# Two heads stacked on the two partition halves in both attentions of an adaLN block

**Profile.** The page is one execution under the profiler, slowest core; times in us unless marked ns, Lnnn a source line. Parts: engine busy times, 40 slices in busy tenths (PEclk is TensorE's granted clock), DMA queues, the critical chain, the costliest instruction groups (busy, mean ns, idle before and its releaser), DMA issues.

```text
span 1944.9 us, 28911 instructions
## 1 busy us (share of the span) xinstructions
PE 1741.7 (90%) x10448; PEld 769.1 (40%) x10448; DVE 1447.3 (74%) x2804; ACT 1125.4 (58%) x1474; POOL 261.7 (13%) x284
## 2 busy tenths in 40 slices
PE   6878999999999898899999999999999863499991
PEld 2333444444444476122222222222222140388881
DVE  5897788888887277989999999999999041255556
ACT  2553566666666444067777777777777710478770
POOL 2333300000000121000000000000000027344441
PEclk8886999999999999589999999999999967799996
DMA  3379643232321565502222222222200238477767
GB/s 116 113 139 286 170 84 56 50 60 46 63 41 21 165 218 153 157 1 37 35 36 39 39 40 40 37 39 36 35 9 9 75 112 289 142 247 246 249 209 278
DMA packets 197215, 204.92 MB, mean 105 GB/s; under 512 B 93586, under 2 KB 154024, under 8 KB 193100
## 3 DMA queue, kind: packets, MB, share of 16 engines
q1 hardware_dynamic: 176332, 167.87, 35.6%
q0 software_dynamic: 8768, 28.98, 4.1%
q10 hardware_dynamic: 11976, 6.26, 1.4%
HBM read 128.12 MB, written 74.39 MB: 104 GB/s over the span
## 4 chain that ended last, share of the span: by engine, by line
PE 65%; DMA 8%; DVE 7%; issue 6%; POOL 5%; ACT 2%; SPq 1%; DVEq 0%; POOLq 0%; ACTq 0%
PE bank L953 20%; PE bank L1014 20%; PE bank L974 17%; DMA ys<-p_y,p_to 5%; DVE a_peak L891 3%; POOL xs L1593 3%; PE bank L977 1%; PE bank L956 1%; ACT a_prob L860 1%; DMA p_b<-b 1%; PE bank L2021 1%; POOL ys L1885 1%; PE bank L1347 1%; POOL p_rstd L341 1%; DMA a_V<-v 1%
## 5 line engine op out<-in xcount | busy, mean ns | idle before, releaser
L891 DVE TENSOR_REDUCE a_peak<-bank 128x1 f32<-128x512 f32 (+3 forms) x1792 | 1035.3, 628 | 152.8 <-PE bank L953 110.8
L860 ACT ACTIVATE a_prob<-bank 128x1024 f32<-128x1024 f32 (+3 forms) x896 | 794.5, 932 | 456.0 <-PE bank L974 291.3
L953 PE MATMUL bank<-a_K,a_Q 72*128 72x512 bf16 (+4 forms) x1792 | 609.4, 376 | 15.3 <-DVE bank L879 5.6
L974 PE MATMUL bank<-a_Q,a_K 74*128 74x512 bf16 (+4 forms) x1792 | 505.7, 358 | 11.4 <-issue 6.6
L1014 PE MATMUL bank<-a_prob,a_V 128*9 128x512 f32 (+4 forms) x3584 | 429.8, 551 | 0.7 <-ACT a_prob L860 0.7
L953 PEld LDWEIGHTS bank<-a_K,a_Q 72*128 72x128 bf16 (+1 forms) x1792 | 174.3, 98 | 516.0 <-DVE a_peak L891 329.2
L974 PEld LDWEIGHTS bank<-a_Q,a_K 74*128 74x128 bf16 (+1 forms) x1792 | 170.3, 98 | 154.6 <-ACT a_prob L860 34.4
L2021 PE MATMUL bank<-p_weights,p_hidden 128*128 128x512 f32 x368 | 133.7, 395 | 1.8 <-DVE p_hidden L1956 1.8
L1014 PEld LDWEIGHTS bank<-a_prob,a_V 128*9 128x9 f32 (+1 forms) x3584 | 55.9, 91 | 152.5 <-issue 135.0
L956 PE MATMUL bank<-mask_qk,ident 128*128 128x128 bf16 x512 | 115.3, 227 | 0.0
L1885 POOL DMA_INDIRECT ys<-p_y,p_to x92 | 94.4, 1026 | 141.0 <-DVE p_y L1964 125.4
(11 more groups left out here) (231 smaller groups left out, 1408.9 us busy)
## 6 DMA issues: line engine op xcount, KB each, us to landing
p_weights<-wcat SPq DMA_DIRECT2D x23, 1536.0 KB
a_Q<-q SPq DMA_DIRECT2D x96, 128.0 KB
q<-p_part SPq DMA_DIRECT2D x24, 384.0 KB, 3.2
a_Q<-q SPq DMA_DIRECT2D x144, 64.0 KB
a_K<-k SPq DMA_DIRECT2D x144, 64.0 KB
p_x<-in_L_attn_x SPq DMA_DIRECT2D x16, 512.0 KB, 6.0
wcat<-pre_cut POOLq DMA_DIRECT2D x8, 1024.0 KB, 6.2
p_pair<-ys SPq DMA_DIRECT2D x16, 512.0 KB, 10.5
```

Source lines behind the costliest of these rows:

```text
L860: act.activation(prob[s % 2][:, 2 * n:2 * n + 2, off:], scores[:, 2 * n:2 * n + 2, off:], ACT.Exp, scale=scale).then_inc(exp_done.sem, 1)
L891: dve.tensor_reduce(peak[:, j * QB + i, c:c + 1], look[:, bank_of[m], 0:n], AX.X, ALU.max).then_inc(look_read.sem, 1)
L953: mm = pe.matmul(look[:, bank_of[m], 0:n], Q[g][0:R, j, i * P:(i + 1) * P], K[g][0:R, j % JK, c * TILE:c * TILE + n], start=True, stop=not ...
L974: mm = pe.matmul(scores[:, j, off:], K[g][:, j % JK, kb * P:(kb + 1) * P], Q[g][:, j, t * TILE + off:(t + 1) * TILE], start=True, stop=not ...
```

**Starting point.**

| | before |
|---|---|
| median of 3 runs | 1941.67 us (1935.79 to 1948.28) |
| the profiled execution | 1946.78 us, span 1944.9 us |
| mean granted TensorE clock | 0.933 |
| TensorE (PE) busy | 1741.7 us, 90% of the span |
| weight loads (PEld) busy | 769.1 us, 40% |
| VectorE (DVE) busy | 1447.3 us, 74% |
| ScalarE (ACT) busy | 1125.4 us, 58% |

**Computes.**

```python
# first attention: 16 heads of width 16, 4 key-value heads, causal
scores = einsum('bqhd,bkhd->bhqk', q, k) * D ** -0.5
scores = where(causal, -inf, scores)
out = einsum('bhqk,bkhd->bqhd', softmax(scores), v)
# second attention: 16 heads, of which 8 features enter, full
scores = einsum('bhsk,bhtk->bhst', Q[..., :8], K) / sqrt(8)
ao = einsum('bhst,bhtv->bhsv', softmax(scores), V)
# then routing, and the two best of eight experts for each token
```

**Patch.** The four heads of a unit are put on two partition halves: heads 0 and 2 on partitions 0 to 63, heads 1 and 3 on 64 to 127. In the first attention the six pairs of parts are cut into two sets of three (48 rows each), which are two accumulated matmuls; the keys are there on both halves. In the second attention six pairs (48 rows) remain of the nine in one set. The looks use the first set alone, so in the first attention three pairs instead of six. The two heads of a pair of score banks are emitted one after the other on the two halves. A mask is now two matmuls of 64 columns with 64 contracted rows instead of one of 128 with 128. The looks go through the three banks in turn, two heads alternating. The loads of Q and K become 24 transfers for a unit, where there were 12 and 18. The diff, without counters that follow from it:

```diff
-        self.ident16 = ctx.enter_context(nc.sbuf_tensor("ident16", [P, P], BF16))
-        self.mask_kq = ctx.enter_context(nc.sbuf_tensor("mask_kq", [P, P], BF16))
-        self.mask_qk = ctx.enter_context(nc.sbuf_tensor("mask_qk", [P, P], BF16))
+        self.ident16 = ctx.enter_context(nc.sbuf_tensor("ident16", [P, HALF], BF16))
+        self.mask_kq = ctx.enter_context(nc.sbuf_tensor("mask_kq", [P, 2, P], BF16))
+        self.mask_qk = ctx.enter_context(nc.sbuf_tensor("mask_qk", [P, 2, P], BF16))
...
+        for r in range(2):
+            half = slice(r * HALF, (r + 1) * HALF)
+            pool.wait_ge(made, 5 + 5 * r)
+            pool.affine_select(out=pr.ident16[half], in_=pr.ident16[half], compare_op=ALU.not_equal, fill=1.0, base=0,
+                               pattern=[[-1, HALF]], channel_multiplier=1).then_inc(made, 1)
+            for x in range(2):
+                pool.affine_select(out=pr.mask_kq[half, x], in_=pr.mask_kq[half, x], compare_op=ALU.is_ge, fill=MASK,
+                                   base=x * HALF, pattern=[[-1, P]], channel_multiplier=1).then_inc(made, 1)
+                pool.affine_select(out=pr.mask_qk[half, x], in_=pr.mask_qk[half, x], compare_op=ALU.is_ge, fill=MASK,
+                                   base=-x * HALF, pattern=[[1, P]], channel_multiplier=-1).then_inc(made, 1)
+        pool.wait_ge(made, 15)
...
-    R = len(pairs) * width
-    JK = 1 if causal else HQ
+    SETS = 2 if causal else 1
+    EACH = len(SIX) // SETS
+    R = EACH * width
+    SL = HQ // 2
+    KL = 1 if causal else SL
...
-    looks = [(j, i, c) for j in range(HQ) for i in range(QB) for c in range(TPB)
+    looks = [(l, i, c, r) for l in range(SL) for i in range(QB) for c in range(TPB) for r in range(2)
              if not causal or c * TILE < (i + 1) * P]
...
     TURN = -1
-    uses = [0, 1, TURN] + list(range(2, NL))
-    bank_of = {m: n % 3 for n, m in enumerate(uses)}
-    if NL % 3 == 0:
-        bank_of[NL - 1] = 1
-
-    def before(m):
-
-        n = uses.index(m)
-        earlier = [w for w in uses[:n] if bank_of[w] == bank_of[m]]
-        return (earlier[-1], False) if earlier else ([w for w in uses if bank_of[w] == bank_of[m]][-1], True)
+    uses = []
+    for u in range(B * UPB):
+        uses += [(u, 0), (u, 1)] + ([(u - 1, TURN)] if u else []) + [(u, m) for m in range(2, NL)]
+    uses.append((B * UPB - 1, TURN))
+    place_of = {use: n for n, use in enumerate(uses)}
...
-    Q = [sb(f"Q{g}", [R + 2, HQ, S], BF16) for g in range(UPB)]
-    K = [sb(f"K{g}", [R + 2, JK, S], BF16) for g in range(UPB)]
-    V = [sb(f"V{g}", [P, JK, KB, width + 1] if causal else [P, KB, JK, width + 1]) for g in range(UPB)]
+    Q = [[sb(f"Q{g}{e}", [P, SL, S], BF16) for e in range(SETS)] for g in range(UPB)]
+    K = [[sb(f"K{g}{e}", [P, KL, S], BF16) for e in range(SETS)] for g in range(UPB)]
+    V = [sb(f"V{g}", [P, 1, KB, width + 1] if causal else [P, KB, HQ, width + 1]) for g in range(UPB)]
...
+    def look_bank(u, m):
+        return place_of[u, m] % 3
...
-        for n, (qi, ki) in enumerate(pairs):
-            rows = slice(n * width, (n + 1) * width)
-            for slot, of, part, heads in ((Q[g], q, qi, HQ), (K[g], k, ki, JK)):
-                feats = of[part, g * heads * width:(g + 1) * heads * width, tok]
-                sp.dma_start(slot[rows, :, :], feats.rearrange("(j d) t -> d j t", d=width)).then_inc(sem, 16)
+        for r in range(2):
+            for n, (qi, ki) in enumerate(SIX):
+                e, at = divmod(n, EACH)
+                rows = slice(r * HALF + at * width, r * HALF + (at + 1) * width)
+                feats = [of[part, g * heads * width:(g + 1) * heads * width, tok]
+                         for of, part, heads in ((q, qi, HQ), (k, ki, 1 if causal else HQ))]
+                sp.dma_start(Q[g][e][rows, :, :], feats[0].rearrange("(l r d) t -> r d l t", r=2, d=width)[r]).then_inc(sem, 16)
+                if causal:
+                    sp.dma_start(K[g][e][rows, 0, :], feats[1]).then_inc(sem, 16)
+                else:
+                    sp.dma_start(K[g][e][rows, :, :], feats[1].rearrange("(l r d) t -> r d l t", r=2, d=width)[r]).then_inc(sem, 16)
...
-                for r, part in ((R, top_hi[g]), (R + 1, top_lo[g])):
-                    sp.dma_start(Q[g][r:r + 1, :, :].rearrange("o j (i q) -> o (j i) q", q=P),
-                                 part[:]).then_inc(shift_in[g].sem, 16)
+                for r in range(2):
+                    for x, part in ((0, top_hi[g]), (1, top_lo[g])):
+                        row = r * HALF + R + x
+                        sp.dma_start(Q[g][-1][row:row + 1, :, :].rearrange("o l (i q) -> o (l i) q", q=P),
+                                     part[r * SL * QB:(r + 1) * SL * QB, :]).then_inc(shift_in[g].sem, 16)
...
+            def emptied(u, m):
+
+                n = place_of[u, m] - 3
+                if n >= 0:
+                    v, w = uses[n]
+                    if w == TURN:
+                        pe.wait_ge(rows_made.sem, rows_made.at(v, 2))
+                    else:
+                        pe.wait_ge(look_read.sem, look_read.at(v, w + 1))
+
             def look_for(b, g, first, last):
 
                 u = b * UPB + g
                 if first == 0:
                     pe.wait_ge(loaded[g].sem, loaded[g].at(b + 1, 0))
                 for m in range(first, last):
-                    j, i, c = looks[m]
+                    l, i, c, r = looks[m]
+                    at = look_bank(u, m)
                     n = min(TILE, (i + 1) * P - c * TILE) if causal else TILE
                     diag = causal and c == i * P // TILE
-                    use, last = before(m)
-                    v = u - 1 if last else u
-                    if use == TURN:
-                        pe.wait_ge(rows_made.sem, rows_made.at(u - 1, 2))
-                    else:
-                        pe.wait_ge(look_read.sem, look_read.at(v, use + 1))
-                    mm = pe.matmul(look[:, bank_of[m], 0:n], Q[g][0:R, j, i * P:(i + 1) * P],
-                                   K[g][0:R, j % JK, c * TILE:c * TILE + n], start=True, stop=not diag)
+                    emptied(u, m)
+                    rows, half = slice(r * HALF, r * HALF + R), slice(r * HALF, (r + 1) * HALF)
+                    mm = pe.matmul(look[:, at, 0:n], Q[g][0][rows, l, i * P:(i + 1) * P],
+                                   K[g][0][rows, l % KL, c * TILE:c * TILE + n], start=True, stop=not diag)
                     if diag:
-                        mm = pe.matmul(look[:, bank_of[m], n - P:n], pr.ident16[:], pr.mask_qk[:], start=False, stop=True)
+                        for x in range(2):
+                            cols = slice(n - P + x * HALF, n - HALF + x * HALF)
+                            mm = pe.matmul(look[:, at, cols], pr.mask_qk[half, x, :], pr.ident16[half, :],
+                                           start=False, stop=(x == 1))
                     mm.then_inc(look_done.sem, 1)
...
             def turn(b, g):
 
-                pe.wait_ge(topped.sem, topped.at(b * UPB + g, 1))
-                pe.transpose(look[0:HQ * QB, bank_of[TURN], 0:P], top[:], pr.ident[:]).then_inc(turned.sem, 1)
+                u = b * UPB + g
+                emptied(u, TURN)
+                pe.wait_ge(topped.sem, topped.at(u, 1))
+                pe.transpose(look[0:HQ * QB, look_bank(u, TURN), 0:P], top[:], pr.ident[:]).then_inc(turned.sem, 1)
 
             def score(b, g, s, n):
 
@@ -967,21 +974,31 @@
                 t, kb = steps[s]
                 off = max(0, kb * P - t * TILE) if causal else 0
                 diag = causal and kb * P >= t * TILE
+                items = (2 * n, 2 * n + 1)
                 if s == 0 and n == 0:
-                    pe.wait_ge(shift_in[g].sem, shift_in[g].at(b, 32))
-                pe.wait_ge(exp_done.sem, exp_done.at(u, 2 * s - 2 + n + 1))
-                for j in (2 * n, 2 * n + 1):
-                    mm = pe.matmul(scores[:, j, off:], K[g][:, j % JK, kb * P:(kb + 1) * P],
-                                   Q[g][:, j, t * TILE + off:(t + 1) * TILE], start=True, stop=not diag)
-                    if diag:
-                        mm = pe.matmul(scores[:, j, off:off + P], pr.ident16[:], pr.mask_kq[:], start=False, stop=True)
+                    pe.wait_ge(shift_in[g].sem, shift_in[g].at(b, 64))
+                pe.wait_ge(exp_done.sem, exp_done.at(u, GROUPS * (s - 1) + n + 1))
+                for e in range(SETS):
+                    for x in items:
+                        first = x % 2 * HALF
+                        rows = slice(first, first + R + (2 if e == SETS - 1 else 0))
+                        mm = pe.matmul(scores[:, x, off:], K[g][e][rows, x // 2 % KL, kb * P:(kb + 1) * P],
+                                       Q[g][e][rows, x // 2, t * TILE + off:(t + 1) * TILE],
+                                       start=(e == 0), stop=(e == SETS - 1 and not diag))
+                if diag:
```

(85 more changed lines are left out.)

**Effect.** Faster: a run takes 3.1% less time than it did.

| | before | after |
|---|---|---|
| median | 1943.0 us | 1884.2 us (1877.5 to 1886.0) |
| ratio, 95% interval | | 0.9693 (0.9653 to 0.9733) |
| span of the profiled execution | 1944.9 us | 1875.7 us |
| TensorE busy | 1741.7 us | 1593.9 us |
| VectorE busy | 1447.3 us | 1418.6 us |

The kernel is 59 us faster; 1908 us with a range of 1860 to 1968 us was forecast. The two traced executions lie 69 us apart (1944.9 and 1875.7 us), so differences read from them are larger than that of the medians. The chain of waits, by engine, shows what changed: first the kernel before, then after.

What follows compares the result with a forecast made beforehand. TensorE was taken to bound both attentions, with VectorE becoming the second's limit. From 1942 us, 42 us gained in the second attention and 8 us lost in the first gave 1908 us, range 1860 to 1968 us.

Steps and rivals of the forecast that it cites:

- TensorE bounds both attentions before: Both attentions, before: TensorE busy 297.88 of 300 us and 249.85 of 250 us; VectorE 231.31 and 228.74 us.
- The products pair, so that TensorE needs five or six slots instead of eight, and VectorE becomes the limit of the second attention: Second attention: scores pair, adjacent second and third look may; 0.22 us slots, 2.1 to 2.3 us of TensorE a step.
- The assumption that halves overlap as column groups do: Products on different row halves overlap like those with V on four column groups, eight instructions in 1.05 us; no row shows it.
- The second attention's unit of 42.6 us, 42 us in all: Second attention: VectorE's 64 looks 40.6 us, about 41.4 with turns and reciprocals, 42.6 with waits, instead of 45.3; sixteen units.
- The first attention 8 us slower by its masks: First attention: split look masks up to 1.8 us, overlapping looks 0.9 back, score masks maybe 1.8; +0.5 us a unit.
- The way to the other side: First attention's doubled score products and masks run serially, some 4 us more a unit; second gains nothing; slower by over 1%: 0.24.

**Why the prediction was right, and where its sizes were off.**

The main cause of the 59 us: in the second attention products of two heads on different partition halves run side by side on TensorE, which takes it below VectorE's time for a unit. A unit of sixteen steps went from 45.3 to 40.5 us, and VectorE, busy for 248.49 of 250 us, now sets its length. With the second attention alone changed the kernel took 1866.8 us against 1943.8 us, so all of the gain is there. That the limit moved is shown by cutting the reduce to half its columns: the changed kernel fell to 1797.9 us and 35.7 us a unit, while the unit of the kernel before stayed at 45.1 us. That products run side by side is seen in their starts: between 1000 and 1250 us, 295 of 788 successive looks and scores start within 0.02 us of the one before, and none of 704 in the kernel before. The six pairs of parts instead of nine are not the cause: with the same six pairs and all heads on one half, none of 372 did, and a step kept its eight separate products (0.44 us each, at half the granted clock). And with the same data and half the reduce, but each pair of scores, and the looks two by two, taken from one half, the unit went from 35.7 to 37.7 us. The Trainium skill, "TensorEngine Tiling (Array Packing)", section "PSUM Bottleneck", says that tiling speeds up TensorE but not the emptying of PSUM, so that a copy out of PSUM may become the bottleneck after a fourfold speedup; here it is a reduce out of PSUM, after less than a twofold one, and the 248.49 us of VectorE agree.

The forecast of 1908 us came within 24 us in part by luck: the second attention gained 33 us more than forecast, and the first attention lost some 10 us more.

- **TensorE bounds both attentions before: right for the second, not tested for the first.** Half a reduce left the second attention's unit of the kernel before at 45.1 us. For the first attention only the busy time speaks, 250.00 us of 250 us.
- **The products pair, so that TensorE needs five or six slots instead of eight, and VectorE becomes the limit of the second attention: right, but other products pair.** The assumption that halves overlap as column groups do held: products on the two halves start 0.01 us apart, as those on the column groups do. With half the reduce a step took 2.20 us, and 2.1 to 2.3 us of TensorE was forecast. But the two scores of a pair were to run side by side, and they mostly start 0.22 us apart; each runs with a look on the other half, in three pairs a step.
- **The second attention's unit of 42.6 us, 42 us in all: mis-sized.** It became 40.5 us, and the second attention gained 75 us. The term that failed is VectorE's time for a unit. The forecast took a reduce at 224.1/353 = 0.635 us and added 1.2 us of waits. But in the stretch it was read from, reduces waited for TensorE, and one that has waited counts with all of its 0.69 us, while in an unbroken row they start 0.60 us apart. The kernel before had a stretch where VectorE ran without a break, the looks ahead of the second attention's first step. From the chain of waits, such a row of reduces before and one after:

```profile
786.43 37.17 DVE a_peak L891 x62
```

```profile
958.74 32.08 DVE a_peak L887 x52
```

  That is 0.60 us each before and 0.617 us each after with all engines at work. 64 reduces are 39.5 us; with turns and reciprocals 40.5 us, and there were no waits to add: VectorE was idle for 1.1 us ahead of 395 reduces.
- **The first attention 8 us slower by its masks: the direction was right, the size and the reason were not.** A pair of 64-column masks costs no more than the one of 128 columns did. In the timeline after, a look of 128 columns and its two masks:

```profile
421.73 0.23 PE L955 MATMUL bank<-a_K,a_Q 48*128 48x128 bf16 x1
421.80 0.22 PE L960 MATMUL bank<-ident,mask_qk 64*128 64x64 bf16 x2
```

  Each lasts about 0.19 us and both 0.22 us, so they start 0.03 us apart, and two take 0.06 us. Units even became shorter, from 30.5 us to some 29 us late in the stage; the first ones were longer. What the forecast left out is the start: the loads of a unit are 24 transfers of queries and keys instead of 12, SyncE issued the first transfer of the maxima, which stands behind the loads, at 177.42 us instead of 163.00 us, and the first copy of sums came 16.1 us later. TensorE's longest wait ahead of the first scores, before and after ("issue" where the profile shows nothing that it waited for):

```profile
PE bank L974 <- issue: 6.6, 1, 6.6
```

```profile
PE bank L985 <- issue: 28.9, 1, 28.9
```

  The granted clock between 150 and 200 us was 0.53, where it was 0.74: it rose to full speed at 196.7 us instead of 175.9 us. Over the whole kernel the first attention's part cost about 18 us, by the two ratios 0.9693 with it and 0.9598 without. The traces agree: from the first look to the last copy of sums the first attention took 516.2 to 518.3 us in three runs with the old one and 531.0 to 539.4 us in five with the stacked one. Moving the first small transfers to ScalarE's queue won some 6 us of the late start, so that the order in the one queue is a part of it and not all. Whether the number of transfers or the bytes (the keys are loaded twice) hold back the rest stays open.
- **The way to the other side, halves that hardly overlap and 2000 us:** did not happen.

**What to carry to other kernels.**

Where an engine that waits now and then is to become the limit, take the time of its operation from a stretch in which it runs without a break, not from its busy time in the stage where it waits. Stacking two heads on the two row halves paid 75 us where one pass contracts everything and VectorE had room. Where each product had to be cut in two, late units gained 1 to 2 us and the later start took more than that. Products on the two halves need not be neighbours in program order to run side by side; it helped that those behind a wait lay on both halves. The order alone was worth 31 us here once VectorE was out of the way.

**What the hardware showed that was not expected.**

With all heads on partitions 0 to 47 in the second attention, TensorE was busy for 250.00 of 250 us and yet the granted clock stayed at 0.50; with 72 rows in the kernel before, and with 48 rows on both halves after, it was 1.00 in a stretch of the same length. In all three it fell to 0.50 when TensorE had been idle ahead of the second attention's first looks, for 5.3 us before, 3.2 us after and 3.2 us with all heads on partitions 0 to 47 (the clock fell at 783.5, 794.1 and 797.3 us). It rose again at 838.1 and 845.3 us in the first two, once the steps ran, and in the third only after 1385.8 us, when the attention was over. A 512-column product then took 0.44 us instead of 0.22 us, and the kernel 2583.8 us. So keeping TensorE busy did not keep the clock, in that one layout; why was not tried.
